# Expert weights stored once in fp32 and split inside the experts stage, with a bounded expert order and the gates carried in the gathered rows

**Profile.** One profiled execution on the slowest core, in us unless ns is written; L12 is line 12 of the kernel. 1 busy time (PEld: TensorE's weight loads), 2 busy tenths in 40 slices (PEclk: granted clock), 3 DMA queues, 4 the chain that ended last, 5 costly groups with the idle time before them and its releaser, 6 DMA issues. The chain is left out here.

```text
span 1599.2 us, 27116 instructions
## 1 busy us (share of the span) xinstructions
PE 1331.5 (83%) x7513; PEld 995.8 (62%) x7514; DVE 927.4 (58%) x1715; ACT 683.9 (43%) x1248; POOL 748.1 (47%) x479
## 2 busy tenths in 40 slices
PE   5997899999999999779997477988788878878970
PEld 4785555555555555357775356878677767777960
DVE  6874777777777777356555895434333433343545
ACT  3332567676766767622222053334333323333430
POOL 4332556564655555332211054556555545556750
PEclk9997899999999999979999788989999999998995
DMA  6778999999999999364331221889999888988878
GB/s 196 199 209 212 252 247 293 248 273 275 268 275 255 275 257 262 126 216 149 106 112 40 103 107 53 207 221 238 260 271 241 218 233 222 263 221 228 158 116 315
DMA packets 184294, 336.63 MB, mean 211 GB/s; under 512 B 37008, under 2 KB 104592, under 8 KB 167856
## 3 DMA queue, kind: packets, MB, share of 16 engines
q1 hardware_dynamic: 149264, 251.55, 52.4%
q0 software_dynamic: 32672, 80.24, 23.8%
q10 hardware_dynamic: 2304, 4.20, 0.7%
HBM read 192.25 MB, written 143.13 MB: 210 GB/s over the span
## 5 line engine op out<-in xcount | busy, mean ns | idle before, releaser
L662 DVE TENSOR_REDUCE a_tops<-a_top_ps 128x1 f32<-128x512 f32 x512 | 329.6, 685 | 143.8 <-PE a_top_ps L733 143.7
L617 ACT ACTIVATE a_probs<-a_logit_ps 128x1024 f32<-128x1024 f32 x256 | 259.9, 1031 | 115.7 <-PE a_logit_ps L743 115.7
L1527 POOL DMA_INDIRECT sums_scr<-e_y,row_sum x128 | 201.7, 1576 | 199.9 <-DMA sums_scr<-e_y,row_sum 155.1
L600 POOL TENSOR_TENSOR a_w_hi<-a_w_turned,a_one 128x2048 fp32r<-128x2048 f32 x32 | 115.1, 3596 | 205.0 <-ACT a_w_turned L633 205.0
L733 PE MATMUL a_top_ps<-k_op,q_op 112*128 112x512 f32 x512 | 190.2, 451 | 3.3 <-DVE a_tops L662 3.0
L1543 ACT ACTIVATE e_relu<-e_h_ps 128x256 f32<-128x256 f32 x128 | 49.0, 383 | 276.9 <-PE e_h_ps L1596 276.9
L1586 PE MATMUL e_turn_x<-ident,xg 128*128 128x128 f32 x512 | 84.5, 291 | 87.9 <-DMA xg<-xn_scr,row_token 79.0
L1568 DVE TENSOR_TENSOR e_hT_lo<-e_turn_h,e_hT_hi 128x256 fp32r<-128x256 f32 x128 | 54.2, 423 | 178.1 <-ACT e_hT_hi L1550 177.9
L1594 PE MATMUL e_h_ps<-w_hi,e_xT_lo 128*128 x512 | 149.9, 293 | 1.1 <-DVE e_xT_lo L1562 0.8
L1595 PE MATMUL e_h_ps<-w_hi,e_xT_hi 128*128 x512 | 148.5, 290 | 0.0
L1596 PE MATMUL e_h_ps<-w_lo,e_xT_hi 128*128 x512 | 148.3, 290 | 0.0
(11 more groups left out here) (275 smaller groups left out, 2722.2 us busy)
## 6 DMA issues: line engine op xcount, KB each, us to landing
wt_scr<-a_w_hi SPq DMA_DIRECT2D x32, 1024.0 KB, 4.3
wt_scr<-a_w_lo SPq DMA_DIRECT2D x32, 1024.0 KB, 7.0
w_hi<-wt_scr SPq DMA_DIRECT2D x32, 1024.0 KB, 8.0
w_lo<-wt_scr SPq DMA_DIRECT2D x32, 1024.0 KB, 11.4
w_raw<-in_L_ffn_W SPq DMA_DIRECT2D x32, 512.0 KB, 5.4
a_w_raw<-in_L_ffn_W SPq DMA_DIRECT2D x32, 512.0 KB, 7.0
q_op<-qT_scr SPq DMA_DIRECT2D x192, 64.0 KB, 5.6
k_op<-kT_scr SPq DMA_DIRECT2D x192, 64.0 KB, 5.5
```

What stands on the lines that cost most here:

```text
L617: act.activation(probs[s % 2][:, 2 * slot:2 * slot + 2, :].rearrange("p j q -> p (j q)"), logit_ps[slot][:], ACT.Exp, scale=1.0 / math.sqr ...
L662: dve.reduce_max(tops[i][:, head, c:c + 1], top_ps[c % 2][:], AX.X).then_inc(top_found, 1)
L1527: pool.indirect_dma_start(out=sums_scr[b % 2], out_offset=bass.IndirectOffsetOnAxis(ap=row_sum[:, b:b + 1], axis=0), in_=y[b % DEEP][:], i ...
```

**Timings so far.**

| | before |
|---|---|
| median of three runs | 1597.72 us |
| the profiled execution: its time | 1600.82 us |
| its span | 1599.2 us |
| granted TensorE clock, mean of the span | 0.93 |
| PE busy | 1331.5 us (83%) |
| VectorE / ScalarE / GpSimd busy | 927.4 / 683.9 / 748.1 us |
| moved by DMA | 336.63 MB, mean 211 GB/s |

**Task.**

```python
def _route(xf, Wr, br):                       # E = 32 experts, K = 6, SCALE = 2.5
    s = sigmoid(xf @ Wr.T + br)
    ...                                       # the best 4 of 8 groups are kept
    idx = top_k(masked, K)[1]
    w = take_along_axis(s, idx, axis=1)
    w = w / (w.sum(-1, keepdims=True) + 1e-20)
    return (idx, w * SCALE)

def step(acc, ew):                            # W1 [E,256,512], W2 [E,512,256]
    w1, w2, g = ew
    h = jnp.square(jax.nn.relu(xf @ w1.T)) @ w2.T
    return (acc + g[:, None] * h, None)
shared = square(relu(hidden @ Ws1.T)) @ Ws2.T
x = x + tanh(g_ffn[0]) * (shared + moe_out)
```

**Patch.** The split moves. `attend` stores the transposed fp32 weights once (1 MB for each expert). `experts` loads them into two raw buffers; ScalarE rounds quarters of 128x512 into `w_hi` and VectorE subtracts into `w_lo`, one quarter for each block of work, with six resident experts instead of four. `route` orders the experts so that the place of each stays within a bound of four blocks (a window) per expert, and writes each block's slot and expert. The gates of all 32 experts are written behind each token's 512 values, so that a gathered row has 544, and VectorE picks the gate with a register. Gathers are eight deep, and a gather is issued behind the scatter of the block eight before it. The six steps that brought the gates into slot order in `mix`, and the gate half of the table in `route`, are gone. The semaphores of `project` are cleared and freed behind `attend`, with a barrier.

```diff
-W_SLOTS = 4
+W_SLOTS = 6
+W_RAW = 2
+W_CHUNK = 4
+W_AHEAD = 1
+WINDOW = BLOCKS // EXPERTS
+ROW = DIM + EXPERTS
+GATHERS = 8
@@ attend, sync
                 def give_expert(it, half):
-                    sp.wait_ge(split_done, 2 * it + half + 1)
-                    for part in range(2):
-                        sp.dma_start(wt_scr[bass.ds(2 * it + half, 1), part].rearrange("o p n -> (o p) n"),
-                                     f32(w_parts[half][part][:])).then_inc(w_out[half], 16)
+                    sp.wait_ge(unit_kept, UNITS * it + 4 * (half + 1))
+                    sp.dma_start(wt_scr[bass.ds(2 * it + half, 1)].rearrange("o p n -> (o p) n"), w_turned[half][:]).then_inc(w_out[half], 16)
@@ attend, gpsimd
-                    for half in range(2):
-                        ...
-                        pool.tensor_tensor(hi[:], w_turned[half][:], one[:].to_broadcast([P, W_COLS]), ALU.mult).then_inc(high_done, 1)
-                        pool.wait_ge(high_done, e + 1)
-                        pool.tensor_tensor(lo[:], w_turned[half][:], f32(hi[:]), ALU.subtract).then_inc(split_done, 1)
@@ mix, sync
+                sp.wait_ge(s["gates_done"], 1)
+                sp.dma_start(xn_scr[:, :, DIM:].rearrange("t p e -> p t e"), gate[:]).then_inc(s["gates_out"], 16)
...
+                sp.wait_ge(s["gates_out"], 16)
@@ mix, vector
-                        dve.tensor_tensor(key[:], chosen[:], over_tiles(number, NT), ALU.mult)
...
-                        for k in range(TOP):
-                            then(dve.tensor_tensor(same[:], key[:], key8[:, :, k:k + 1].to_broadcast([P, NT, EXPERTS]), ALU.is_equal))
-                            then(dve.tensor_tensor(gate_same[:], same[:], gate[:], ALU.mult))
-                            then(dve.reduce_sum(slot_gates[:, :, k], gate_same[:], AX.X))
@@ new function, called by route and experts
+def load_turned(sp, u, wt_scr, w_raw, w_in, expert_at):
+    e = sp.value_load(expert_at[0:1, u:u + 1], min_val=0, max_val=EXPERTS - 1)
+    sp.dma_start(w_raw[u % W_RAW][:], wt_scr[bass.ds(e, 1)].rearrange("o p n -> (o p) n")).then_inc(w_in[u % W_RAW], 16)
@@ route, sync
-                for e in range(W_SLOTS):
-                    for part in range(2):
-                        sp.dma_start(f32(w_parts[part][:, e, :]), wt_scr[e, part]).then_inc(w_in[e], 16)
+                sp.wait_ge(order_done, 1)
+                for u in range(W_RAW):
+                    load_turned(sp, u, wt_scr, w_raw, w_in, expert_at)
@@ route, vector: about 25 small steps that order the experts, with two round trips to TensorE; then the table
+                    for k in range(TOP):
+                        dve.tensor_scalar(at_block[t % 3][:, k, :], number[:], block_of[:, t, k:k + 1], token_of[:, t, k:k + 1],
+                                          ALU.is_equal, ALU.mult)
+                    dve.tensor_tensor(at_row[t % 3][:], numbers, row_of[:, t, :].to_broadcast([P, TOP, P]), ALU.is_equal).then_inc(row_spread, 1)
@@ experts, sync
-                        end = sp.value_load(expert_end[0:1, bass.ds(e - W_SLOTS, 1)], min_val=0, max_val=BLOCKS)
-                        sp.wait_ge(y_done, end + 1)
-                        for part in range(2):
-                            sp.dma_start(f32(w_parts[part][:, j, :]), wt_scr[bass.ds(e, 1), part].rearrange("o p n -> (o p) n")) \
-                                .then_inc(w_in[j], 16)
+                for u in range(W_RAW, EXPERTS):
+                    sp.wait_ge(w_low, W_CHUNK * (u - W_RAW + 1))
+                    load_turned(sp, u, wt_scr, w_raw, w_in, expert_at)
@@ experts, gpsimd
-                for s in range(-2, BLOCKS + 2):
-                    b = s + 2 + DEEP
-                    if b < BLOCKS:
-                        pool.wait_ge(x_turned, b - DEEP + 1)
-                        pool.indirect_dma_start(out=xg[b % DEEP][:], ...)
-                    if s >= 2:
-                        b = s - 2
-                        pool.wait_ge(y_kept, b + 1)
-                        wait(pool, added[b % 2], 16 * (b // 2))
-                        pool.indirect_dma_start(out=sums_scr[b % 2], ..., compute_op=ALU.add)
+                for b in range(BLOCKS):
+                    pool.wait_ge(y_kept, b + 1)
+                    wait(pool, added[b % 2], 16 * (b // 2))
+                    pool.indirect_dma_start(out=sums_scr[b % 2], ..., compute_op=ALU.add)
+                    n = b + GATHERS
+                    if n < BLOCKS:
+                        pool.indirect_dma_start(out=xg[b % GATHERS][:], ...)
@@ experts, scalar and vector: one or two quarters behind each step, SPLITS = {1: (0,), 2: (1, 2), 3: (3,)}
+                    act.copy(w_hi[chunk_of(u, c)], w_raw[u % W_RAW][:, c * CHUNK:(c + 1) * CHUNK]).then_inc(w_high, 1)
+                    dve.tensor_tensor(w_lo[chunk_of(u, c)], w_raw[u % W_RAW][:, c * CHUNK:(c + 1) * CHUNK], f32(w_hi[chunk_of(u, c)]),
+                                      ALU.subtract).then_inc(w_low, 1)
@@ experts, vector
-                        dve.tensor_scalar(y[(r - 2) % DEEP][:], y_ps[i][:], row_gate[:, bass.ds(s - 2, 1)], None, ALU.mult).then_inc(y_kept, 1)
+                        expert = dve.value_load(block_expert[0:1, s - 2:s - 1], min_val=0, max_val=EXPERTS - 1)
+                        dve.tensor_scalar(y[(s - 2) % DEEP][:], y_ps[i][:], xg[(s - 2) % GATHERS][:, bass.ds(expert + DIM, 1)], None,
+                                          ALU.mult).then_inc(y_kept, 1)
@@ experts, tensor
-                    plan = pe.value_load(block_plan[0:1, bass.ds(s, 1)], min_val=0, max_val=EXPERTS * EXPERTS - 1)
...
+                        w_slot = bass.ds(pe.value_load(block_plan[0:1, bass.ds(s, 1)], min_val=0, max_val=W_SLOTS - 1), 1)
...
+                        w_slot = bass.ds(pe.value_load(block_plan[0:1, bass.ds(s - 2, 1)], min_val=0, max_val=W_SLOTS - 1), 1)
@@ main
+        nc.clear_and_free_semaphores(passing)
+        nc.all_engine_barrier()
```

More of the change, by code:

```diff
@@ L566, in _ @@
                 for half in range(2):
-                    sp.wait_ge(w_out[half], 32 * NG)
+                    sp.wait_ge(w_out[half], 16 * NG)
                 for quad in range(2):
@@ L836, in mix @@
         tanh_ffn, br_rows = sb("m_tanh_ffn", [P, 1]), sb("m_br", [P, EXPERTS])
-        number_i, number = sb("m_number_i", [P, EXPERTS], mybir.dt.int32), sb("m_number", [P, EXPERTS])
-        scores, minus_exp, one_more, score, weight, gate, key, same, gate_same = (
-            sb(f"m_{n}", [P, NT, EXPERTS]) for n in "scores minus_exp one_more score weight gate key same gate_same".split())
+        scores, minus_exp, one_more, score, weight, gate = (
+            sb(f"m_{n}", [P, NT, EXPERTS]) for n in "scores minus_exp one_more score weight gate".split())
         high01, low01, high23, low23, top1, mid, low_top, top2, group_on = (
@@ L1110, in choose @@
                         then(dve.tensor_scalar(share[:], inverse[:], SCALE, tanh_ffn[:], ALU.mult, ALU.mult))
[L1111 to L1115, removed]
-                        for k in range(TOP):
-                            then(dve.tensor_tensor(same[:], key[:], key8[:, :, k:k + 1].to_broadcast([P, NT, EXPERTS]), ALU.is_equal))
-                            then(dve.tensor_tensor(gate_same[:], same[:], gate[:], ALU.mult))
-                            then(dve.reduce_sum(slot_gates[:, :, k], gate_same[:], AX.X))
+                        dve.tensor_tensor(gate[:], weight[:], share[:].to_broadcast([P, NT, EXPERTS]), ALU.mult).then_inc(s["gates_done"], 1)
                 def batch(b, tiles, before, last):
@@ L1262, in route @@
         over, blocks = sb("over", [P, EXPERTS, NT]), sb("blocks", [P, EXPERTS])
-        ends = [blocks] + [sb(f"ends{i}", [P, EXPERTS]) for i in range(5)]
-        starts, starts128 = sb("starts", [P, EXPERTS]), sb("starts128", [P, EXPERTS])
+        sums = [sb(f"sums{i}", [P, 2, EXPERTS]) for i in range(6)]
+        light, less, both, part, kind, key = (sb(n, [P, EXPERTS]) for n in "light less both part kind key".split())
+        key_own, sooner, sooner_n, lead_own, sooner_lead, starts_own, rank_on = (
+            sb(n, [EXPERTS, EXPERTS]) for n in "key_own sooner sooner_n lead_own sooner_lead starts_own rank_on".split())
+        key1, rank1, ahead1, lead1, base1, most1, most2, shift1, start1 = (
+            sb(n, [EXPERTS, 1]) for n in "key1 rank1 ahead1 lead1 base1 most1 most2 shift1 start1".split())
+        lead_ps, starts_ps, expert_ps = (es.enter_context(nc.psum_tensor(f"r_{n}_ps", [P, 512], F32)) for n in ("lead", "starts", "expert"))
+        starts128 = sb("starts128", [P, EXPERTS])
         place0, place1, place = (sb(n, [P, NT, EXPERTS]) for n in ("place0", "place1", "place"))
@@ L1282, in route @@
             sem(f"r_{n}") for n in ("step", "consts", "counted", "tokens_done"))
[L1283 to L1297, removed]
+        row_spread, tabled, slot_done, slot_turned = (sem(f"r_{n}") for n in ("row_spread", "tabled", "slot_done", "slot_turned"))
```

(110 more changed lines are left out.)

164 lines of the change are left out of this document (70 added, 94 removed).

**Effect.** Change in run time: +1.3%.

The changed kernel took 1618.28 us, median of four runs (1616.3 to 1621.87), against 1597.55 us for the kernel before in the runs beside it. The ratio is 1.0131, 95% interval 1.0094 to 1.0169: slower by 1.3%, about 21 us, where 54 us faster was forecast (range 1505 to 1578 us).

What follows compares the result with a forecast made beforehand. In experts TensorE was the nearest bound, with waits from transfers slowed by weight loads; in attention TensorE was the limit. Terms -45 - 9 - 16 + 21 - 5 = -54 us gave 1543 us, range 1505 to 1578.

Steps and rivals of the forecast that it cites:

- Weight traffic slows gathers and scatters, and halving it brings 45 us: Experts stage: weight loads share the DMA engines; half the bytes give about 4.1 us per block, 45 us over 128 blocks.
- The added rounding and subtraction fit, since ScalarE and VectorE are busy for 70 and 81 of 200 us: Experts stage: the added split work finds room on ScalarE and VectorE, busy 70 and 81 of 200 us.
- The strongest way to a slower kernel: Experts stage: scatter round trip sets the pace, VectorE's register load and split add 0.5 us per block; about 1640 us; slower 0.09.
- The stages before, -9 us: Ahead of the experts pipeline, with its initial gathers and splits: terms of -9, -16, +21 and -5 us.
- The gate steps: Before the experts stage: leaving VectorE's chain saves 13 us, storing the gates gives back perhaps 4.
- The table loop: In `route`: 3.0 us per tile falls to 2.0 without the gate half and GpSimd, 16 us over 16 tiles.
- the ordering steps: Before the experts stage: ordering the experts costs about 9 us.
- The eight gathers: Initial gathers before the experts pipeline: four more of them cost 5 us.
- the first eight splits: Before the experts pipeline: the initial weight splits cost 4 us.
- Attention: Attention stage: TensorE is the limit, so only 5 us are gained, for its last split and store.
- the barrier: Before the experts stage: the semaphore barrier costs 3 us.

**Why the prediction was wrong.**

The forecast was 1543 us, 54 us faster; measured was 1618.28 us, 1.3% slower. The main cause of the slowdown is where the last quarter of each weight split stands (an expert's weights are rounded and subtracted in four quarters): on VectorE behind the scaling of the preceding block's result, while TensorE waits for it at the head of every window of four blocks. That is 89.1 us in 29 waits of about 3.07 us. Moving the quarters one block earlier, with the same work, removed these waits and took the kernel from 1618.3 to 1562.7 us. Shrinking the same quarters from 512 to 8 columns where they stood left 79.4 us of waits and 1592.3 us.

- **Weight traffic slows gathers and scatters, and halving it brings 45 us.** Right in mechanism, and too small. The kernel before with only the loads of the weights' low parts left out took 1537.5 us, 60 less, its pipeline of 128 blocks 490.9 instead of 551.7 us. The estimate read the pace of the last 60 us, where the loads had run out, at "under 4.24 us" per block and took 4.1; the pipeline with half the loads ran at 490.9 / 127 = 3.87. The 60 us held an empty tail: from 1500 to 1550 us TensorE was busy for 49.88 us with 337 matmul records at full clock, and at 24 for each block that is 3.6 us per block. The product was off as well, as 4.49 - 4.1 over 128 blocks is 50 us and not 45. The estimate counted idle time only: 22.3 of the 60.8 us were TensorE's busy time, as the granted clock rose from 0.94 to 0.98. In the changed kernel TensorE's 79 us of waits for gathered rows did vanish, and the new wait took their place. The Trainium skill, "DMA: Bandwidth & Descriptors", section "Issuing engines are not separate DMA queues", says that transfers from SyncE and GpSimd run on the same 16 DMA engines and interleave; this case agrees, as loads issued by SyncE delayed gathers issued by GpSimd (7.4 us to landing with the full loads, 5.9 with half; in the full-load kernel 4.2 us for gathers that had no weight load in flight in their first 4 us, 8.6 for the others).
- **"The added rounding and subtraction fit, since ScalarE and VectorE are busy for 70 and 81 of 200 us."** This is the step that failed. A busy share says that there is room, not where. VectorE had room, but the quarter stood behind an instruction that waits for TensorE's last matmul, and TensorE's next one waited for the quarter. The diff showed it: four quarters spread to the last block of the window, a TensorE wait for all quarters of one expert more than the window's own, and the subtraction placed behind the block's scaling. The prediction checked the amount of work against idle time and never wrote this chain out. The work itself cost less. Moving the quarters saved 3.4% of the kernel before; shrinking them to 8 columns saved 1.5% where they stood and 1.0% once moved, where the wait for the low part of the rows fell from 18.8 to 2.0 us.
- **The strongest way to a slower kernel.** The prediction named the scatter's own round trip with a register load and split of 0.5 us per block. The slower kernel came, by another route: GpSimd's wait for landing scatters fell from 155 to 1 us. It was only hidden: with the quarters one block earlier it is 92.5 us again. The register load that mattered was TensorE's, 0.73 us behind the wait at the head of each window; placed ahead of it, the kernel took 1580.4 us. The waits also drag the clock down: with 0.73 us less per wait TensorE's busy time in the pipeline fell from 480.2 to 463.6 us, its granted clock rising from 0.93 to 0.96.
- **The stages before, -9 us.** Measured about -4. The gate steps gave 10.5 us up to the start of `route`, against 9 forecast. The table loop takes 2.40 us per tile instead of 3.01, 10 us in all and not the 16 estimated; the ordering steps cost 7.3, forecast 9. The eight gathers and the first eight splits cost 5.4 and 4.7 us (forecast 5 and 4). Attention gave nothing back: its end and the barrier came 2.2 us later together, although between 300 and 500 us the DMA moved 202 instead of 272 GB/s, with TensorE busy 189.8 and 190.3 us.

The gain from lighter traffic was real, and one wait ate it; with that wait gone the changed kernel is 35 us below the kernel before, not the 54 forecast. What is not settled: with the quarters shrunk and moved, TensorE's busy time is still 10 us above that of the kernel before with half the loads (459.8 and 449.9 us) at the same granted clock of 0.98, and no run here says why.

**What to carry to other kernels.**

When work moves to an engine that looks idle, write out for each consumer's wait what stands ahead of the awaited instruction in the producer's queue: if that waits in turn for the consumer, the pipeline has a bubble however idle the engine is. Give such work a whole block of slack, and load registers ahead of a wait, not behind it. And when one wait is removed, expect the next: here 47 us of gather and row waits came up as soon as 89 us went.

**What the runs showed of the hardware.**

- A register load behind a semaphore wait costs TensorE 0.73 us per wait (3.07 to 2.34 us); ahead of the wait, the first matmul began 0.24 us after the awaited subtraction had ended. On VectorE the load before each scaling shows as 0.45 to 0.67 us of idleness in the places looked at; in the kernel before, which has no such load, no idle time of this kind is listed.
- Short idleness is often paid twice. Of 30 waits of about 3.07 us, 23 were followed by a stretch at half clock, 12 of them with the 12 matmuls right behind the wait in it. Half clock filled 82 of the 574 us of the changed pipeline, 44 with waits of 2.34 us and 14 with the waits removed, and kernels that shortened or removed waits won 14 to 22 us of busy time besides.
- Transfers that nobody waits for set the pace of others: 29 MB less weight traffic was worth 60 us. Gathers of 128 rows with no weight load in flight in their first 4 us landed after 4.2 to 4.8 us (medians of the eight kernels), the others after 5.4 to 8.6 us. At unchanged bytes, the kernel with the quarters one block earlier had more of the second kind, and its median rose from 4.5 back to 6.8 us.
